# A slot-scheduled attention and FFN kernel: the next batch's work in other slots, both silus by a tanh

### What does this kernel compute?

```python
x = L0_attn_x                                    # (4, 512, 128) f32
xn = layernorm(x)
# 16 heads of 8; rel. positions clipped to -64..64
logits = q @ k.T + einsum('bhqd,qkd->bhqk', q, embK[idx])
w = softmax(logits)
s = (w @ v + einsum('bhqk,qkd->bhqd', w, embV[idx])) @ Wo.T + bo
# every operand of fp4_linear is quantised in blocks of 16 and dequantised
h = silu(fp4_linear(xn, w_gate)) * fp4_linear(xn, w_up)      # width 352
g = silu(fp4_linear(h, w_down))
out = x + s * g
```

### Which lines change?

The next batch's key projection moves from slot 20 to 30, its values are written in two slots, its key parts go out in slot 38 instead of 31, and the loads of queries and keys stand in other slots. Each silu is made from a tanh: the weights are copied with a factor of 0.5, ScalarE takes tanh of half the gate, and VectorE computes (tanh + 1) times the half gate straight from PSUM; the exponential, the reciprocals, the copies out of PSUM and two products on GpSimd go. The product with up is taken in its own slot, and steps of the second quantisation move by a few slots.

```diff
-BATCH_JOBS = {"xn": 3, "q": 5, "v": 18, "k": 20}
+BATCH_JOBS = {"xn": 3, "q": 5, "v": 18, "k": 30}
+Q_LOADS = (33, 35, 36, 37, 39, 40)
+K_LOADS = (41, 43, 45, 49, 53, 57)
...
# sync
-                if due_batch(n, 31):
-                    write_k_parts(due_batch(n, 31))
+                if due_batch(n, 38):
+                    write_k_parts(due_batch(n, 38))
                 for i in range(6):
-                    if due_batch(n, 33 + i):
-                        load_q(2 * due_batch(n, 33 + i), i)
-                    if due_batch(n, 39 + i * 2):
-                        load_k(due_batch(n, 39 + i * 2), i)
-                    if due_batch(n, QT * NH + 1 + i):
-                        load_q(2 * due_batch(n, QT * NH + 1 + i) + 1, i)
+                    if due_batch(n, Q_LOADS[i]):
+                        load_q(2 * due_batch(n, Q_LOADS[i]), i)
+                    if due_batch(n, K_LOADS[i]):
+                        load_k(due_batch(n, K_LOADS[i]), i)
+                    if due_batch(n, QT * NH + 3 + 4 * i):
+                        load_q(2 * due_batch(n, QT * NH + 3 + 4 * i) + 1, i)
...
# gpsimd
-                u = due(n, 13)
-                    pool.tensor_tensor(f_g[:, :], f_g[:, :], f_e[:, :], ALU.mult).then_inc(g_f, 1)
-                u = due(n, 16)
+                u = due(n, 14)
                     quant_t(1, u, f_g[:, :])
-                u = due(n, 42)
-                    pool.tensor_tensor(ffn_gate[:, :], ffn_f[:, :], ffn_e[:, :], ALU.mult).then_inc(g_o, 1)
...
# scalar
-                    act.activation(f_e[:, :], p_m[:, 0:F], ACT.Exp, scale=-1.0)
-                    act.activation(f_g[:, :], p_m[:, 0:F], ACT.Copy).then_inc(m_free, 1)
+                    act.activation(f_e[:, :], p_m[:, 0:F], ACT.Tanh).then_inc(a_tanh, 1)
...
-                    act.activation(ffn_e[:, :], p_m[:, 0:P], ACT.Exp, scale=-1.0)
-                    act.activation(ffn_f[:, :], p_m[:, 0:P], ACT.Copy).then_inc(m_free, 1)
+                    act.activation(ffn_e[:, :], p_m[:, 0:P], ACT.Tanh).then_inc(a_otanh, 1)
...
# vector
-                        dve.reciprocal(third, third).then_inc(v_f, 1)
-                    dve.reciprocal(ffn_e[:, :], ffn_e[:, :]).then_inc(v_o, 1)
-                    dve.tensor_scalar(f_e[:, :], f_e[:, :], 1.0, None, ALU.add).then_inc(v_f, 1)
+                    dve.scalar_tensor_tensor(out=f_g[:, :], in0=f_e[:, :], scalar=1.0, in1=p_m[:, 0:F],
+                                             op0=ALU.add, op1=ALU.mult).then_inc(m_free, 1)
+                    dve.scalar_tensor_tensor(out=ffn_gate[:, u % 2, :], in0=ffn_e[:, :], scalar=1.0, in1=p_m[:, 0:P],
+                                             op0=ALU.add, op1=ALU.mult).then_inc(m_free, 1)
...
                 b = due_batch(n, BATCH_JOBS["v"] + 1)
-                    write_values(b)
+                    write_values(b, 0, 2)
+                b = due_batch(n, BATCH_JOBS["v"] + 2)
+                    write_values(b, 2, QT)
```

More of the change, by code:

```diff
@@ L178, in build @@
         ffn_e = sb("ffn_e", [P, P])
-        ffn_f = sb("ffn_f", [P, P])
-        ffn_gate = sb("ffn_gate", [P, P])
+        ffn_gate = sb("ffn_gate", [P, 2, P])
         pv_q = sb("pv_q", [P, NH, DK])
@@ L293, in build @@
         g_q = [sem("quant_x_pool_steps"), sem("quant_h_pool_steps")]
[L294 to L297, removed]
+        a_tanh = sem("gate_tanh_ready")
+        a_otanh = sem("output_tanh_ready")
         a_pv = sem("pv_copied")
@@ L593, in _ @@
                     finish_quant(0, u)
-                u = due(n, 13)
-                if u is not None:
-                    pool.wait_ge(v_f, 4 * u + 4)
-                    pool.wait_ge(m_free, JOB[("up", u)] + 1)
-                    pool.tensor_tensor(f_g[:, :], f_g[:, :], f_e[:, :], ALU.mult).then_inc(g_f, 1)
-                u = due(n, 16)
+                u = due(n, 14)
                 if u is not None:
@@ L636, in _ @@
                     pool.wait_ge(m_free, JOB[("wo", v)] + 1)
-                    pool.wait_ge(g_o, v + 1)
-                    pool.tensor_tensor(y, y, ffn_gate[:, :], ALU.mult).then_inc(g_end, 1)
+                    pool.wait_ge(m_free, JOB[("down", v)] + 1)
+                    pool.tensor_tensor(y, y, ffn_gate[:, v % 2, :], ALU.mult).then_inc(g_end, 1)
                     pool.wait_ge(g_end, 2 * v + 1)
@@ L741, in copy_weights @@
                 if k < 2:
-                    act.activation(gate_up_w[:, k, :], p_m[:, 0:F], ACT.Copy).then_inc(m_free, 1)
+                    act.activation(gate_up_w[:, k, :], p_m[:, 0:F], ACT.Copy, scale=(0.5, 1.0)[k]).then_inc(m_free, 1)
                 else:
-                    act.activation(down_w[:, 0:2, :].rearrange("p a b -> p (a b)"), p_m[:, 0:2 * P], ACT.Copy)
-                    act.activation(down_w[0:96, 2, :], p_m[0:96, 2 * P:3 * P], ACT.Copy).then_inc(m_free, 1)
+                    act.activation(down_w[:, 0:2, :].rearrange("p a b -> p (a b)"), p_m[:, 0:2 * P], ACT.Copy, scale=0.5)
+                    act.activation(down_w[0:96, 2, :], p_m[0:96, 2 * P:3 * P], ACT.Copy, scale=0.5).then_inc(m_free, 1)
             for n in range(SLOTS):
@@ L771, in _ @@
                     if u:
-                        act.wait_ge(g_o, u)
-                    act.activation(ffn_e[:, :], p_m[:, 0:P], ACT.Exp, scale=-1.0)
-                    act.activation(ffn_f[:, :], p_m[:, 0:P], ACT.Copy).then_inc(m_free, 1)
+                        act.wait_ge(m_free, JOB[("down", u - 1)] + 1)
+                    act.activation(ffn_e[:, :], p_m[:, 0:P], ACT.Tanh).then_inc(a_otanh, 1)
                 b = due_batch(n, BATCH_JOBS["xn"] + 1)
@@ L900, in _, with write_values @@
             add_end(64, P, 2, 0).then_inc(v_vb, 1)
-            def write_values(b):
+            def write_values(b, first, last):
                 job_full(dve, "v", b)
@@ L910, in write_values @@
                 v4 = p_m[:, :].rearrange("p (t h d) -> p t h d", t=QT, d=DK)
-                for t in range(QT - 1):
+                for t in range(first, min(last, QT - 1)):
                     for e in range(2):
@@ L914, in write_values @@
                                           v_bias[:, e, :].rearrange("p (h d) -> p h d", d=DK), ALU.add)
-                dve.tensor_tensor(vv[:, b % 2, 6, :, 0:DK], v4[:, QT - 1],
-                                  v_bias[:, 2, :].rearrange("p (h d) -> p h d", d=DK), ALU.add)\
-                   .then_inc(m_free, 1)
+                if last == QT:
+                    dve.tensor_tensor(vv[:, b % 2, 6, :, 0:DK], v4[:, QT - 1],
+                                      v_bias[:, 2, :].rearrange("p (h d) -> p h d", d=DK), ALU.add)\
+                       .then_inc(m_free, 1)
             def partial_rows(n):
@@ L973, in quant_round @@
                    .then_inc(v_q[kind], 1)
-            write_values(0)
+            write_values(0, 0, QT)
             dve.wait_ge(s_wf, 16 * 7)
@@ L1012, in _ @@
                     quant_round(0, u)
-                u = due(n, 15)
+                u = due(n, 13)
                 if u is not None:
                     quant_scale(1, u)
-                u = due(n, 17)
+                    quant_recip(1, u)
+                u = due(n, 16)
                 if u is not None:
                     quant_exponent(1, u)
-                u = due(n, 35)
+                u = due(n, UNIT_JOBS["down"] + 1)
                 if u is not None:
-                    dve.wait_ge(m_free, JOB[("down", u)] + 1)
-                    dve.tensor_scalar(ffn_e[:, :], ffn_e[:, :], 1.0, None, ALU.add).then_inc(v_o, 1)
+                    dve.wait_ge(a_otanh, u + 1)
+                    if u >= 2:
+                        dve.wait_ge(g_end, 2 * (u - 2) + 1)
+                    dve.scalar_tensor_tensor(out=ffn_gate[:, u % 2, :], in0=ffn_e[:, :], scalar=1.0, in1=p_m[:, 0:P],
+                                             op0=ALU.add, op1=ALU.mult).then_inc(m_free, 1)
                 v = due(n, UNIT_JOBS["wo"] + 1)
@@ L1033, in _ @@
                     quant_max(0, u, xn[:, u, :])
[L1034 to L1039, removed]
-                        dve.reciprocal(third, third).then_inc(v_f, 1)
-                u = due(n, 10)
+                u = due(n, UNIT_JOBS["up"] + 1)
                 if u is not None:
@@ L1044, in _ @@
                     dve.tensor_tensor(f_g[:, :], f_g[:, :], p_m[:, 0:F], ALU.mult).then_inc(m_free, 1)
-                u = due(n, 14)
+                u = due(n, 12)
                 if u is not None:
-                    dve.wait_ge(g_f, u + 1)
+                    dve.wait_ge(m_free, JOB[("up", u)] + 1)
                     quant_max(1, u, f_g[:, :])
@@ L1051, in _ @@
                     quant_round(1, u)
-                u = due(n, 39)
-                if u is not None:
-                    dve.wait_ge(v_o, 2 * u + 1)
-                    dve.reciprocal(ffn_e[:, :], ffn_e[:, :]).then_inc(v_o, 1)
                 v = due(n, RELV_END)
@@ L1074, in _ @@
                 if u is not None:
-                    dve.wait_ge(m_free, JOB[("gate", u)] + 1)
```

(14 more changed lines are left out.)

### What did one profiled run look like?

One profiled execution on the slowest core, in us unless ns is written; L12 is line 12 of the kernel. 1 busy time (PEld: TensorE's weight loads), 2 busy tenths in 40 slices (PEclk: granted clock), 3 DMA queues, 4 the chain that ended last, 5 costly groups with the idle time before them and its releaser, 6 DMA issues.

```text
span 496.7 us, 16840 instructions
## 1 busy us (share of the span) xinstructions
PE 401.9 (81%) x6431; PEld 316.4 (64%) x6431; DVE 379.9 (76%) x999; ACT 377.8 (76%) x765; POOL 339.3 (68%) x432
## 2 busy tenths in 40 slices
PE   3413777998898996989799987988899999998884
PEld 1102555777677684777567775867767676777663
DVE  6798488797679697887679697976688787979742
ACT  2203897989789996889588987887698989888850
POOL 5464547568495968786766958786587868686454
PEclk9999999999899999999899999999799999999995
DMA  6586654367744453467743453668535353535200
GB/s 174 141 157 143 164 155 130 107 199 168 165 113 129 114 177 113 147 178 164 164 122 95 111 167 107 176 164 180 120 110 144 93 168 104 163 97 143 63 13 16
DMA packets 93197, 66.53 MB, mean 134 GB/s; under 512 B 4988, under 2 KB 92862, under 8 KB 93118
## 3 DMA queue, kind: packets, MB, share of 16 engines
q1 hardware_dynamic: 93118, 65.47, 49.9%
HBM read 42.25 MB, written 23.21 MB: 132 GB/s over the span
## 4 chain that ended last, share of the span: by engine, by line
PE 36%; ACT 21%; DMA 13%; issue 13%; POOL 8%; DVE 6%; SPq 3%; DVEq 0%; POOLq 0%; ACTq 0%
PE p_t L1111 10%; ACT pT L717 8%; PE p_pv L1213 8%; DMA d_skew<-d_rows 7%; ACT lrow L709 7%; PE p_rv L1236 4%; DMA win<-d_skew 4%; PE p_s L1185 4%; PE p_m L1275 2%; PE p_m L1288 2%; PE p_m L1111 2%; POOL d_rows L565 2%; DVE lrow L936 1%; ACT pv_sb L791 1%; PE p_m L1149 1%
## 5 line engine op out<-in xcount | busy, mean ns | idle before, releaser
L936 DVE CUSTOM_DVE_ANT_1 lrow<-p_s,win 128x512 f32<-128x512 f32 x240 | 161.2, 672 | 79.6 <-PE p_s L1185 72.3
L709 ACT ACTIVATE lrow<-lrow,mins 128x512 f32<-128x512 f32 x256 | 188.8, 738 | 2.2 <-DVE mins L936 2.2
L1111 PE MATMUL p_t<-ident,lrow 128*128 128x128 f32 x1024 | 159.5, 278 | 29.7 <-ACT pT L717 26.0
L717 ACT ACTIVATE pT<-p_t 128x512 f32<-128x512 f32 x256 | 156.0, 610 | 1.4 <-PE p_t L1111 1.4
L1111 PEld LDWEIGHTS p_t<-ident,lrow 128*128 128x128 f32 x1024 | 117.8, 142 | 57.8 <-issue 32.1
L1185 PE MATMUL p_s<-k_st,q_st 96*128 96x128 bf16 (+1 forms) x640 | 100.7, 256 | 9.2 <-DMA k_st<-d_parts 4.9
L565 POOL TENSOR_TENSOR d_rows<-d_rows,steps 128x512 f32<-128x512 f32 x64 | 82.1, 1283 | 5.0
L562 POOL TENSOR_TENSOR steps<-band,d_rows 128x512 f32<-128x512 f32 x64 | 69.2, 1081 | 11.5 <-ACT d_rows L725 11.4
L1213 PE MATMUL p_pv<-pT,vv 128*9 128x128 f32 x2048 | 69.8, 278 | 0.7 <-ACT pT L717 0.7
L1185 PEld LDWEIGHTS p_s<-k_st,q_st 96*128 96x128 bf16 x640 | 48.3, 98 | 25.3 <-issue 8.3
L1213 PEld LDWEIGHTS p_pv<-pT,vv 128*9 128x9 f32 x2048 | 50.3, 92 | 12.5 <-issue 10.9
(11 more groups left out here) (150 smaller groups left out, 664.9 us busy)
## 6 DMA issues: line engine op xcount, KB each, us to landing
d_skew<-d_rows SPq DMA_DIRECT2D x64, 256.0 KB, 3.3
win<-d_skew SPq DMA_DIRECT2D x32, 512.0 KB, 4.0
win<-d_skew SPq DMA_DIRECT2D x32, 384.0 KB, 3.5
d_parts<-qk_parts SPq DMA_DIRECT2D x12, 224.0 KB, 3.1
k_st<-d_parts SPq DMA_DIRECT2D x8, 336.0 KB
k_st<-d_parts SPq DMA_DIRECT2D x8, 224.0 KB
d_parts<-qk_parts SPq DMA_DIRECT2D x12, 128.0 KB, 3.9
q_st<-d_parts SPq DMA_DIRECT2D x16, 96.0 KB
```

Of the source, the lines that this page charges most:

```text
L709: act.activation(lrow[:, n % LRING, :], lrow[:, n % LRING, :], ACT.Exp, bias=mins[:, n % 8:n % 8 + 1], scale=-1.0).then_inc(a_p, 1)
L717: act.activation(pT[:, n % PRING, :, :].rearrange("p a b -> p (a b)"), p_t[n % 2][:, :], ACT.Copy)\
L936: dve.tensor_tensor_reduce(halves[0], halves[1], rel, -1.0, BIG, ALU.add, ALU.min, mins[:, n % 8:n % 8 + 1]).then_inc(v_l, 1)
L1111: return pe.transpose(dst, src, ident[0:rows, 0:rows])
```

### How fast was the old version?

| | before |
|---|---|
| median of 3 runs | 498.1 us |
| profiled execution, its time and its span | 499.59 us, 496.7 us |
| TensorE busy (weight loads) | 401.9 us, 81% (316.4 us) |
| VectorE busy | 379.9 us, 76% |
| ScalarE busy | 377.8 us, 76% |
| GpSimd busy | 339.3 us, 68% |
| chain that ended last: TensorE, ScalarE, DMA, issue, GpSimd, VectorE | 36, 21, 13, 13, 8, 6% |

### Faster or slower?

The edit cost 6.3% of the run time.

The changed kernel takes 527.4 us (526.3 to 530.6, four runs) against 497.8 us for the kernel before (four runs), 1.063 times as long (95% interval 1.058 to 1.067). The ratios here are taken over the fast runs and so differ a little from the quotient of the medians, which is 1.060.

The account below looks back on a forecast made before the run. No engine alone was taken to bound the kernel: TensorE is busy 81%, and waits alternate between its transposes and ScalarE's passes. The terms summed as 498 - 8 - 8 + 30 = 512, stated as 510 us, range 498 to 520.

Parts of the forecast that it names:

- the sixth load: Second-half queries, slot 23, behind the write of slot 86: lands at about 195, TensorE stands about 9 us, in three batches.
- The prediction's other side: Queue runs some slots ahead of TensorE: stall only 3 us, units gain 1 us each, 483 us; chance of faster 0.11.
- lighter engines: Work removed from ScalarE, VectorE and GpSimd in each unit of 16 slots: about 0.5 us per unit, 8 us in all.
- this term: TensorE's wait for late queries in slot 20 of three batches: 27 us plus slower clock, 30 us in all.
- slower clock: TensorE behind each of the three waits for queries: about 1 us each.
- the gains: 8 us off from lighter engines in the units, 8 us from the moved value and key work, a little more absorbed.
- the next batch's work: Values in two parts, key projection moved away: most of 2.7 us per batch back, 8 us over three batches.
- absorb some of the stall: Lighter engines may absorb a little more, taking the forecast from the sum of 512 us to 510 us.
- the prediction's own sum: Whole kernel: 498 - 8 - 8 + 30 = 512 us, then given as 510 us.

Follow-up runs that it names:

- the silus alone: Changed kernel with all of the next batch's work back in its old slots, keeping tanh silus, up product and second-quantisation steps: 497.6 us, 0.9992.

### Why was the prediction right in its cause and wrong in its size?

- **The main cause of the loss is the second half of the queries, loaded too late.** The prediction said that the sixth load, put behind the queue's write of slot 86, would reach TensorE some 9 us after it is needed in slot 84, in three batches. That held: TensorE waited 24.2 us in three waits, the longest 8.1. With only these loads put back into slots 1 to 6 the changed kernel took 496.8 us instead of 527.4; with only these loads moved, the kernel before took 526.1 us instead of 497.2.
- **Most of it is the one load and what stands before it in the queue, not the spreading.** With the sixth load alone moved from slot 23 to slot 19, ahead of that write, the changed kernel took 502.8 us, 24.6 us less; in the traced run, of 505.0 us, 8.8 us of the wait were left, 5.3 of them in the last batch.
- **The queue did not run ahead.** The prediction's other side was that lighter engines would let the queue gain on TensorE, so that the stall shrinks to 3 us. In the trace before, the write of slot 86 was issued 5.3 us after slot 84's product began (185.62 to 190.90); in the changed kernel, 5.0 us after TensorE began to wait for it (187.75 to 192.73).
- **The size of this term was right.** Predicted: 27 us of wait and 1 us each of slower clock, 30 in all. Measured: 527.4 - 496.8 = 30.6 us. That the sum came so close is in part luck, for two errors cancel: the waits are 24 us and not 27, and what follows them 6 us and not 3. From slot 84 to slot 88 the changed kernel took 7.50 us (196.72 to 204.22), with the loads put back 5.46 (188.38 to 193.84). The clock granted to TensorE over the wait and the slots behind it was 0.69, in the four slots after them 1.00; from 191 to 201 it was 0.50, and four transposes took 1.06 us behind the wait and 0.60 before it, so TensorE ran at the lower of its two levels, 1.2 instead of 2.4 GHz, after standing idle. The Trainium skill ("TensorE: Matmul & The Clock Gate", What's actually happening) says of this that the throttled state is the default and that activity releases it; the trace agrees.
- **The step that failed: the gains.** The prediction took off 8 us for lighter engines, half a microsecond per unit, 8 us for the next batch's work, and 2 us more because lighter engines might absorb some of the stall. None of it is there: the silus alone left the kernel at 497.6 us against 497.2, and the whole change with only the query loads put back took 496.8. With the gains at zero the prediction's own sum is 498 + 30 = 528 us, against the 527.4 measured.
- **The lighter engines gave nothing.** With the silus alone the kernel took 497.6 us against 497.2 (ratio 0.9957 to 1.0028). In slots 224 to 240 both kernels need 25.2 us; VectorE's work there fell from 20.66 to 16.88 us and became idle time, TensorE's is 23.07 and 22.87 us of the 25.2. The prediction took part of the removed work to lie on the path, with no row for it. The trace before had one: on the chain that ended last, the reciprocals of the gate stand only twice in the whole run, 0.8 us each, and those behind the down product never; between slots 224 and 240 it goes mostly over TensorE and ScalarE (about 12 and 10 of the 25 us, VectorE 1.3), and no reciprocal of a silu is on it. ScalarE did lose 0.5 us in those slots, and TensorE's up product gained a wait, since VectorE and not ScalarE now frees the gate's bank: 6.9 us in all with the silus alone, against 0.1 before (its weight loads waited 10.7 us against 3.7). Whether the one ate the other wasn't tried apart.
- **A cost that stayed away.** The tanh brought no further table load; both traces show two, of 1.28 us each. The Trainium skill ("ScalarE: Activation LUTs", Table sets: the hidden batching unit) lists exp and tanh in one set, and the trace agrees.
- **The moved key work gave back what it won.** The prediction expected most of 2.7 us per batch to come back. It does, for a while: slots 84 to 88 take 5.46 us with the key projection moved (the query loads put back), 8.02 with it in its old place (the silus alone). But slots 92 to 104 then take 21.62 us against 17.58. Of these 4.0 us, 1.4 are more work on TensorE (busy 17.59 us against 16.22), as the key projection itself now falls here. The largest of TensorE's waits, 1.76 us, is for GpSimd: its 1.94 us step on the key parts stands ahead of the small products that TensorE needs. How the rest divides was not tried apart.

The timeline of that place, from the run with the query loads put back, shows GpSimd's key split (`qk_parts`), the quantised rows behind it (`xq`), and TensorE waiting for them:

```profile
216.49 1.05 POOL L562 TENSOR_TENSOR steps<-band,d_rows 128x512 f32<-128x512 f32 x1
217.62 1.56 POOL L565 TENSOR_TENSOR d_rows<-d_rows,steps 128x512 f32<-128x512 f32 x1
219.14 1.94 POOL L529 TENSOR_TENSOR qk_parts<-qk,qk_parts 128x896 bf16<-128x896 f32 x1
221.05 0.45 POOL L550 TENSOR_TENSOR xq<-xq,xqT 128x128 f32<-128x128 f32 x1
221.57 0.40 POOL L552 TENSOR_TENSOR xq<-xq,qscale 128x128 f32<-128x128 f32 x1
```

```profile
222.03 0.33 PE L1093 MATMUL p_m<-ident,xq 128*128 128x128 f32 x1 [1.76 <-POOL xq L552]
```

In sum the two places come out even: 496.8 us with the key work moved, 497.6 with it where it was.

### What carries over to other kernels?

Before a load is moved in a static schedule, find the slot of its first reader, and then the time at which the queue really reaches the new place: what counts is the wait of whatever stands ahead of it in that queue, here a write that hangs on GpSimd, and not the slot's number. Price a gain on an engine only by a wait of the pacing engine that ends on it; 58 us less work on VectorE (379.9 to 321.4 in the run of the silus alone) moved this kernel by nothing that could be measured. And when work is moved, look at the place where it lands as well as the one it leaves: here 3.5 us won over slots 80 to 92 were lost again in slots 92 to 104, which took 4.0 us more.

### What was not expected of the hardware?

A wait of 8 us on TensorE cost about 10: 24.2 us of waits stand against 30.6 us of time. Behind the wait in slot 84 TensorE ran at the lower clock (granted 0.69 over 8.4 us) while the other engines had little work in hand; how the 6.4 us divide between the two wasn't tried apart. And in the kernel before with only these loads moved, which has 59 us more work on VectorE than the changed kernel (377.8 against 318.6), the three waits were hardly longer (25.5 us): the load was released by GpSimd's rows and the queue's transfers, behind one VectorE step of slot 83 that takes 0.52 us in both kernels.
